# Convolution rows built in place in a ring of three, with squares over the finished row and a separate second product for q

## What was changed

Three row buffers replace two for k0, q0 and q_rest: the third is the memory that held the first products. The first product is now written into the row's own buffer, the GpSimd DMA adds the second product to it there, and VectorE's seven taps go on in the same place. The squares are written over the row that they read, not into junk buffers. The q0 tile's second product gets `ao_rest`, four slots which the junk of the squares had used, so it no longer waits for the DMA that reads `second_mem` for k0, nor k0's for q0's. The wait for the squares of an earlier row moves from VectorE's first tap (two rows back) to ScalarE's first product (three rows back). The squares of an even k0 row move from ahead of `take_pairs(r, 1)` to behind `take_pixels("k0", r, (2, 3))`.

```diff
--- before.py
+++ after.py
@@ -205,9 +205,6 @@
         ao_main, ao_rest = sb("ao_main", [P, OWN, W]), sb("ao_rest", [P, OWN, W])
         result = sb("result", [P, 2, 6, W])
         second_mem = sb("second_mem", [P, 8, W])
-        junk_more = sb("junk_more", [P, 2, W])
-        junk_spare = logits_mem[:, 4 * W:6 * W].rearrange("p (s w) -> p s w", w=W)
-        junk = [ao_rest[:, s] for s in range(4)] + [junk_more[:, s] for s in range(2)] + [junk_spare[:, s] for s in range(2)]
 
         u_start = {m: PAD * sum(U_RING[n] * SLOTS[n] for n in STAGE1[:i]) for i, m in enumerate(STAGE1)}
         u = {m: u_mem[:, u_start[o]:u_start[o] + U_RING[o] * SLOTS[m] * PAD].rearrange("p (q s w) -> p q s w", q=U_RING[o], w=PAD)
@@ -216,19 +213,23 @@
         def two(first, n):
             return [conv_mem[:, first:first + n], conv_mem[:, first + n:first + 2 * n]]
 
-        conv = {"k0": two(0, 8), "q0": two(16, 4), "q_rest": two(24, 2), "k_rest": [conv_mem[:, 28:36]] * 2,
+        result_slots = result[:, :, :, :].rearrange("p q s w -> p (q s) w")
+        q_rest_mem = logits_mem[:, 0:4 * W].rearrange("p (s w) -> p s w", w=W)
+        third_row = {"k0": result_slots[:, 0:8], "q0": result_slots[:, 8:12], "q_rest": q_rest_mem[:, 0:2]}
+        conv = {"k0": two(0, 8) + [third_row["k0"]], "q0": two(16, 4) + [third_row["q0"]],
+                "q_rest": two(24, 2) + [third_row["q_rest"]], "k_rest": [conv_mem[:, 28:36]],
                 "v0": two(0, 8), "v_rest": two(16, 4)}
 
-
-
-        result_slots = result[:, :, :, :].rearrange("p q s w -> p (q s) w")
-        q_rest_products = logits_mem[:, 0:4 * W].rearrange("p (s w) -> p s w", w=W)
-        first_mem = {"k0": result_slots[:, 0:8], "q0": result_slots[:, 8:12], "q_rest": q_rest_products[:, 0:2],
-                     "v0": qk_mem[:, 2 * HEADS * W:].rearrange("p (s w) -> p s w", s=8), "v_rest": conv_mem[:, 32:36]}
-        second = {"k0": second_mem[:, :, :], "q0": second_mem[:, 0:4], "q_rest": q_rest_products[:, 2:4]}
+        def conv_row(m, r):
+            return conv[m][r % len(conv[m])]
+
+        first_mem = {"v0": qk_mem[:, 2 * HEADS * W:].rearrange("p (s w) -> p s w", s=8), "v_rest": conv_mem[:, 32:36]}
+        second = {"k0": second_mem[:, :, :], "q0": ao_rest[:, :, :], "q_rest": q_rest_mem[:, 2:4]}
 
         def first(m, r):
-            return first_mem[RING_OF[m] if r < 2 else m]
+            if m in STAGE1:
+                return conv_row(m, r)
+            return third_row[RING_OF[m]] if r < 2 else first_mem[m]
 
         k0_t = qk_mem[:, 0:2 * P * CHUNKS].rearrange("p (x c s) -> p x c s", x=2, s=CHUNKS)
         k_rest_t = [qk_mem[:, 2 * P * CHUNKS:2 * C * CHUNKS].rearrange("p (x c s) -> p x c s", x=2, s=CHUNKS),
@@ -268,7 +269,7 @@
         weights_scaled, bias_ready, pads_zeroed, diag_made = sem("weights_scaled"), sem("bias_ready"), sem("pads_zeroed"), sem("diag_made")
         x_loaded = [sem("x_loaded0"), sem("x_loaded1")]
         u_ready, u_evac = sem("u_ready"), sem("u_evac")
-        first_made = {m: sem(f"first_made_{m}") for m in first_mem}
+        first_made = {m: sem(f"first_made_{m}") for m in DVE_TILES + STAGE2}
         second_made = {m: sem(f"second_made_{m}") for m in DVE_TILES}
         second_added = {m: sem(f"second_added_{m}") for m in DVE_TILES}
         taps_done = {m: sem(f"taps_done_{m}") for m in NAMES}
@@ -540,7 +541,7 @@
                             s, half = 4 * (j % 2) + a, j // 2
                         else:
                             s, half = a, j
-                        mm = pe.transpose(small_bank(f)[:, P * a:P * (a + 1)], conv[m][r % 2][:, s, P * half:P * (half + 1)], ident[:, :])
+                        mm = pe.transpose(small_bank(f)[:, P * a:P * (a + 1)], conv_row(m, r)[:, s, P * half:P * (half + 1)], ident[:, :])
                     mm.then_inc(small_ready, 1)
 
             def rest_to_pixels(r):
@@ -550,7 +551,7 @@
                 bank = small_bank(f).rearrange("p (x e l c) -> p x l e c", x=2, e=2, l=2)
                 for half in range(2):
                     for l in range(2):
-                        mm = pe.transpose(bank[:, half, l], conv["q_rest"][r % 2][:, l, P * half:P * (half + 1)], ident[:, :])
+                        mm = pe.transpose(bank[:, half, l], conv_row("q_rest", r)[:, l, P * half:P * (half + 1)], ident[:, :])
                 mm.then_inc(small_ready, 1)
 
             def pairs_to_pixels(r, e):
@@ -785,7 +786,7 @@
                     act.wait_ge(squared, n)
                 for s in slots:
                     slot = FIRST_SLOT[tile] + s
-                    ins = act.activation(junk[s], conv[tile][r % 2][:, s, :], ACT.Square,
+                    ins = act.activation(conv_row(tile, r)[:, s, :], conv_row(tile, r)[:, s, :], ACT.Square,
                                          accum_out=sq_part[:, slot, at:at + 1])
                 ins.then_inc(squared, 1)
 
@@ -796,18 +797,19 @@
                     act.wait_ge(scores_done, ROWS1)
                     act.wait_ge(small_ready, small_index["k_rest", ROWS1 - 2, 1, 1] + 1)
                     act.wait_ge(squared, squared_at["set1", ROWS1 - 2])
-                elif r or m in STAGE2:
-                    tile, step = (m, r - 1) if r else (RING_OF[m], ROWS1 - 1)
-                    act.wait_ge(taps_done[tile], tap_count(tile, step, FIRST_ON_DVE[tile]))
+                elif m in STAGE2 and r == 0:
+                    used(act, RING_OF[m], ROWS1 - 3)
+                elif m in STAGE2:
+                    act.wait_ge(taps_done[m], tap_count(m, r - 1, FIRST_ON_DVE[m]))
+                elif r >= 3:
+                    used(act, m, r - 3)
                 act.activation(first(m, r), u[m][:, g % 4, :, 0:W], ACT.Identity, scale=taps[:, i, 0:1]).then_inc(first_made[m], 1)
 
             def second_tap(m, r):
                 g, i = first_set(m) + r, NAMES.index(m)
 
-                before = {"k0": [("q0", r)], "q0": [("k0", r + 1)], "q_rest": [("q_rest", r)]}[m]
-                for tile, steps in before:
-                    if steps:
-                        act.wait_ge(second_added[tile], DMA * steps)
+                if r:
+                    act.wait_ge(second_added[m], DMA * r)
                 act.activation(second[m], u[m][:, g % 4, :, 1:1 + W], ACT.Identity, scale=taps[:, i, 1:2]).then_inc(second_made[m], 1)
 
             def begin_products(tiles, r):
@@ -853,9 +855,10 @@
                     end_products(DVE_TILES, r + 2)
                 take_u(groups[1])
                 if even:
-                    square("k0", r)
                     take_pairs(r, 1)
                 take_pixels("k0", r, (2, 3))
+                if even:
+                    square("k0", r)
                 if r + 2 == ROWS1:
                     first_tap("v0", 0)
                 take_u(groups[2])
@@ -1063,7 +1066,7 @@
             def tap(m, r, k):
 
                 g, (dy, dx) = first_set(m) + r, TAPS[k]
-                acc = before = conv[m][r % 2]
+                acc = before = conv_row(m, r)
                 if k == FIRST_ON_DVE[m]:
                     before = first(m, r)
                     if m in DVE_TILES:
@@ -1075,8 +1078,6 @@
                         dve.wait_ge(v_stored[m][r % 2], (DMA if m == "v0" else 2 * DMA) * (r // 2))
                     elif m in STAGE2:
                         used(dve, RING_OF[m], ROWS1 - 2 + r)
-                    elif r >= 2:
-                        used(dve, m, r - 2)
                 else:
                     dve.wait_ge(taps_done[m], tap_count(m, r, k - 1))
                 if dx == 0 and (dy == 2 or r == 0) or (k == FIRST_ON_DVE[m] and r == 0):
```

## The computation

```python
def _L0_conv_ref(x, qkv_w, dw_w, proj_w, temperature):      # x is already group-normalised
    qkv = jnp.einsum('oc,bchw->bohw', qkv_w, x)              # 1x1 convolution, 192 -> 576 channels
    qkv = depthwise_conv_3x3(qkv, dw_w)                      # 9 taps per channel, padding SAME
    q, k, v = jnp.split(qkv, 3, axis=1)                      # each reshaped to (b, 8 heads, 192, -1)
    q = _l2norm(q); k = _l2norm(k)                           # needs the sum of squares of each row
    attn = softmax(jnp.einsum('bhcn,bhdn->bhcd', q, k) * temperature)
    out = jnp.einsum('bhcd,bhdn->bhcn', attn, v)
    return jnp.einsum('oc,bchw->bohw', proj_w, out.reshape(b, c, h, w))

return x + _L0_conv_ref(_gn(x), ...)
```

## Where the time went without the edit

| | us |
|---|---|
| median of 3 runs (1891.32 to 1901.68) | 1895.41 |
| the profiled execution's own time | 1895.49 |
| its span on the slowest core (core 7) | 1893.7 |
| busy in the span: PE / DVE / ACT | 1422.7 / 1514.6 / 1025.7 |
| stretch 300 to 1330 us (stage 1), busy: PE / DVE / ACT | 880.94 / 841.62 / 745.40 |
| stretch 1400 to 1890 us (stage 2), busy: PE / DVE / ACT | 387.07 / 428.16 / 179.04 |
| DMA share in those two stretches | 0.45 / 0.93 |
| granted TensorE clock in those two stretches | 0.96 / 0.89 |

### One profiled run, no edit

How to read it: one execution, slowest core, us unless ns; L and a number is a source line. 1 busy time by engine, 2 the same in 40 slices (tenths; PEclk the granted TensorE clock), 3 DMA queues, 4 the chain that set the end, 5 groups by cost and what they waited for, 6 DMA issues and landing times.

```text
span 1893.7 us, 20700 instructions; the slowest of 8 cores (1869.4 to 1893.7 us)
## 1 busy us (share of the span) xinstructions
PE 1422.7 (75%) x7706; PEld 693.1 (37%) x7706; DVE 1514.6 (80%) x1189; ACT 1025.7 (54%) x2411; POOL 133.3 (7%) x145
## 2 busy tenths in 40 slices
PE   0003578888888888888888888888883788888896
PEld 0002124444344344344354444344440433333342
DVE  6775376788788788778878888788768999999990
ACT  0001347777676676676686686686763244333331
POOL 0000000000000000000000000000000011011111
PEclk9999799999999999999998999999996799999998
DMA  9996534443444444534544544544354699999998
GB/s 313 340 342 158 115 76 99 106 106 78 106 100 83 107 91 91 109 81 94 116 92 79 120 99 78 113 101 82 94 141 123 180 255 293 292 273 300 279 270 229
DMA packets 174436, 293.74 MB, mean 155 GB/s; under 512 B 10080, under 2 KB 151200, under 8 KB 165120
## 3 DMA queue, kind: packets, MB, share of 16 engines
q1 hardware_dynamic: 132144, 196.72, 37.8%
q0 software_dynamic: 26064, 70.53, 20.0%
q10 hardware_dynamic: 16128, 25.17, 4.1%
HBM read 183.32 MB, written 50.34 MB: 123 GB/s over the span
## 4 chain that ended last, share of the span: by engine, by line
ACT 26%; DMA 25%; PE 21%; DVE 19%; issue 8%; SPq 1%; ACTq 0%; POOL 0%; DVEq 0%; POOLq 0%
DVE conv_mem L1085 16%; DMA result<-second_mem 15%; PE psum L498 11%; DMA u_mem<-x_k 6%; ACT ao_rest L788 6%; PE psum L503 6%; ACT u_mem L734 5%; ACT second_mem L811 4%; ACT logits_mem L788 2%; ACT qk_mem L747 2%; DVE qk_mem L1000 2%; ACT result L802 2%; PE psum L543 1%; ACT junk_more L788 1%; DMA x_ring<-x_k 1%
## 5 line engine op out<-in xcount | busy, mean ns | idle before, releaser
L1085 DVE SCALAR_TENSOR_TENSOR conv_mem<-u_mem,taps,conv_mem 128x1024 f32<-128x1024 f32 (+2 forms) x814 | 1202.0, 1549 | 32.8 <-ACT u_mem L734 31.8
L498 PE MATMUL psum<-x_ring,w_main 128*128 128x512 f32 (+2 forms) x1512 | 446.1, 599 | 179.0 <-ACT u_mem L734 138.6
L734 ACT ACTIVATE u_mem<-psum,u_bias 128x512 f32<-128x512 f32 (+1 forms) x412 | 247.7, 657 | 335.9 <-PE psum L503 319.6
L1085 DVE SCALAR_TENSOR_TENSOR conv_mem<-u_mem,taps,result 128x2048 f32<-128x2048 f32 x68 | 123.5, 1817 | 216.9 <-ACT ao_rest L788 136.4
L498 PEld LDWEIGHTS psum<-x_ring,w_main 128*128 128x128 f32 (+2 forms) x1512 | 144.3, 154 | 384.2 <-issue 160.9
L503 PE MATMUL psum<-x_ring,w_rest 64*128 64x512 f32 (+2 forms) x1512 | 245.5, 600 | 0.0
L582 PE MATMUL psum<-qk_mem 128*96 128x192 f32 (+1 forms) x960 | 170.5, 338 | 18.5 <-ACT ao_main L760 18.5
L525 PE MATMUL psum<-u_mem,pair_diag 64*64 64x512 f32 x1536 | 172.2, 592 | 1.5 <-ACT u_mem L734 1.5
L582 PEld LDWEIGHTS psum<-qk_mem 128*96 128x96 f32 x960 | 158.4, 178 | 40.5 <-ACT ao_main L760 22.0
L788 ACT ACTIVATE ao_rest<-conv_mem 128x256 f32<-128x256 f32 x384 | 157.8, 442 | 1.5
L1000 DVE BATCH_NORM_STATS2 qk_mem<-u_mem 128x6 f32<-128x512 f32 x192 | 116.2, 679 | 40.9 <-DMA u_mem<-x_k 40.9
(11 more groups left out here) (109 smaller groups left out, 1124.0 us busy)
## 6 DMA issues: line engine op xcount, KB each, us to landing
u_mem<-x_k SPq DMA_DIRECT2D x23, 2048.0 KB, 19.7
x_ring<-x_k SPq DMA_DIRECT2D x34, 1024.0 KB, 10.2
result<-second_mem POOLq DMA_DIRECT2D x32, 1024.0 KB, 7.8
x_ring<-x_v SPq DMA_DIRECT2D x18, 1024.0 KB, 12.6
x_ring<-x_k SPq DMA_DIRECT2D x68, 256.0 KB, 10.9
result<-second_mem POOLq DMA_DIRECT2D x32, 512.0 KB, 4.7
v_rows<-conv_mem SPq DMA_DIRECT2D x16, 1024.0 KB, 10.8
a_rows<-conv_mem ACTq DMA_DIRECT2D x15, 768.0 KB, 11.4
```

The source lines that it names most:

```text
L498: pe.matmul(to, w_main[:, c:c + width], x_ring[:, x_set % 2, s:s + 2 * chunks - 1:2, :], start=True, stop=False)
L734: ins = act.activation(rows, bank, ACT.Identity, bias=u_bias[:, i:i + 1])
L1085: dve.scalar_tensor_tensor(acc, u[m][:, (g + dy) % 4, :, dx:dx + W], taps[:, i, k:k + 1], before, ALU.mult, ALU.add).then_inc(taps_done[m], 1)
```

## Forecast, written ahead of the run

Stage 1 was taken to be bound by TensorE and ScalarE handing banks to each other. 3.6 us per even row, 16 times, is 58 us, plus 2 us from odd rows: 1895.4 - 60 gives 1835 us, range 1812 to 1862.

## Timing with the edit

Change in run time: -3.3%.

The changed kernel is faster: its time is 0.9674 of the kernel before's, 95% interval [0.9605, 0.9743]. Of its six executions three, at 1826.88, 1835.14 and 1844.47 us, enter this ratio; the other three, at 1912 to 1997 us, ran with one die at a lower granted clock and are left out. So the gain is 62 us (0.0326 x 1898.26) on the first chip and 82 us (0.0430 x 1908.8) on the second.

The account below looks back on a forecast made before the run.

Parts of the forecast that it names:

- TensorE and ScalarE set the pace, VectorE's wait for squares costs nothing: Stage 1: TensorE and ScalarE handing banks to each other set the pace; ending VectorE's 135.0 us wait alone gains about nothing.
- TensorE's 4.32 us wait shrinks by about 3.3 us: Even rows, stage 1: TensorE's wait for the pair eviction falls from 4.32 to about 1 us.
- Perhaps 1.6 us more, as the four matmuls behind the stall ran slow: Even rows: TensorE's four matmuls after its wait took 3.58 us against 1.98 elsewhere; perhaps 1.6 us to gain.
- The squares' new place gives back 1 to 2 us per even row: Even rows: k0 squares now precede the q0 evictions, so the 0.97 us wait at L565 grows to about 2 to 3.
- ScalarE would be ready for the pairs in time: Even rows: with q0's own buffer and the squares moved, ScalarE is ready before TensorE makes the pairs, at 935.04 us.
- Net 3.6 us per even row, and 2 us in all from the odd rows: Stage 1: 3.6 us net per even row, 16 times, 58 us; 2 us more from shorter stalls of odd rows.
- The start of stage 2 shifts along unchanged: Passage to stage 2: it hangs on the last ScalarE and TensorE steps, so it moves earlier with no change in length.
- The number of instructions and the DMA bytes stay: Whole kernel: the change alters neither the instruction count nor the bytes moved by DMA.

## Review

### Why the prediction was right, and where its steps were not

The main cause: the second-product buffer that k0 and q0 shared. With a buffer of its own for q0's second product, and the squares' junk partly in bfloat16 to make room for it, the kernel took 1805.5 us where it had taken 1896.5, ratio 0.9515. Before, ScalarE stood 2.9 to 4.5 us in each even row, 3.7 on average, for the DMA that read k0's second product; behind that came the eviction for which TensorE stood 3.5 us on average. Without the stall TensorE stands 0.77 us there, and its lower clock costs it an estimated 1.0 us of two rows where it had cost 3.3 (half of the time that the trace has at 1.2 GHz, core 7).

The prediction said 1835 us, 60 us less; measured were 62 us (ratio 0.9674) and, in a second comparison on another chip, 82 us (0.9570). Step by step, with the means of twelve even rows of core 7 (before, with the change):

- "TensorE and ScalarE set the pace, VectorE's wait for squares costs nothing." Right, and shown from both sides. With three row buffers alone, which end this wait, the ratio was 0.9998 [0.9974, 1.0021]: VectorE then waited 137.6 us for second products where it had waited 153.2 us for squares. The change with two row buffers and this wait kept gained 79 us. The prediction's reason was a little too strong: besides TensorE's 0.8 us, ScalarE too had waited for VectorE once, 3.5 us.
- "TensorE's 4.32 us wait shrinks by about 3.3 us." The mechanism is right, the size was read from the longest wait of 13. In rows of that kind it shrank by 3.55 us (4.32 to 0.77); on average by 2.75 (3.52 to 0.77).
- "Perhaps 1.6 us more, as the four matmuls behind the stall ran slow." Right: 3.58 to 1.88 us in the row shown, 1.69 us on average for all the work behind the wait. The granted clock in these matmuls was 0.51 before and 1.00 after, so the wait had cost TensorE its higher clock as well.
- "The squares' new place gives back 1 to 2 us per even row." Right in size: the wait at the q0 evictions grew by 0.83 us, and the stretch from there to the scores by another 0.61 us, since in half of these rows TensorE ran at its lower clock there. But the prediction counted the move, together with the buffer, as a reason why ScalarE would be ready for the pairs in time, and this step failed. The buffer alone already brings the pair eviction ahead of the pairs. Beside it the move only costs: 1819.3 us against 1805.5 on one chip, 0.9570 against 0.9497 on the other, 14 us both times. Only on the kernel with the shared buffer does it help, by 25 us (0.9867), since there it shortens the chain behind the stall.
- "Net 3.6 us per even row, and 2 us in all from the odd rows." Too small. Two rows went from 71.3 to 65.5 us on core 7, 5.9 us, and by 4.9 us on the typical core. The terms that the prediction had come to 2.75 + 1.69 - 1.44 = 3.0. The other 2.9 lie where it had no term or nearly none: 1.12 us in the score matmuls, which took 7.1 us in ten of twelve even rows before and 5.4 in ten of twelve now, at the higher clock; 0.81 us between the two pair convolutions, mostly waits for input rows that no longer occur; and 0.95 us from the scores to the next even row, 0.70 of it waits. For this last stretch, which holds the odd row, the prediction had 2 us in all sixteen; they are 15.
- "The start of stage 2 shifts along unchanged." Failed by 4 us. From the start of the last pair convolution of stage 1 to VectorE's second row of v were 54.1 us on every core before (core 7: 1355.9 to 1410.0), and 58.0 to 59.6 us with the change (core 7: 1265.5 to 1323.5). The squares' new place brings this: with the buffer alone the stretch stays 54.1 on every core, and where nothing but the squares was moved it is 58.3 to 59.6. Before, the eight squares of that last even row were made while TensorE was still at the pairs, and ScalarE's first v product began 7.8 us after the start of the pairs. Moved, they stand between the evictions and that product, which begins after 11.0 us, and VectorE waits for it.
- "The number of instructions and the DMA bytes stay." Right for the bytes (293.74 MB) and for the counts of the compute engines; the total fell from 20700 to 20604.

So the sum of 60 us came close to 62 in the first comparison through errors of opposite sign, which is luck: stage 1 gained more, the squares' place took back more in the passage to stage 2, and in the profiled execution the slowest core was a disturbed one. From its first to its last pair convolution core 7 gained 82.5 us, and 84.0 us in all (1893.7 to 1809.7); the slowest core with the change was core 1, 23.6 us behind, with a granted clock of 0.79 to 0.85 between 740 and 930 us, where two rows took up to 73.6 us. The third row buffer does not bring this stretch: in a second profile of the changed kernel no core has it in stage 1, and the ratios agree with and without that buffer (0.9570 and 0.9584, and 0.9497 and 0.9515 with the squares in their old place). Nor does the change seem to bring it: the kernel before, on the second chip, had an execution in which cores 6 and 7 had a mean clock of 0.926 and the other six 0.938 to 0.948. What sets it off stays open.

Most of the 14 us that the move of the squares costs is found. As medians of the eight cores, first to last pair convolution took 992.1 us with the buffer alone and 1000.5 with the squares moved as well, and the passage to stage 2 54.1 and 58.3: 12.6 us together. The two kernels also differ in where the squares are written, but eight squares take 3.3 us either way, and the longer wait and passage are there too where only the place was changed. The last 1 to 2 us stay open; the length of stage 2 differs by up to 15 us between the cores of one execution.

### What to carry to other kernels

- When two products take turns in one buffer and a DMA reads it between them, the in-order engine that fills it stands until the transfer has landed (here 3.7 us on average, of 7.8 us from issue to landing), and everything behind it in its program comes late. The Trainium skill, Perfetto Trace Analysis, section "Optimization Strategy" under "Identifying Performance Opportunities", reads a gap that repeats at the same place as a possible sign of too few buffers; the traces agree, with 2.9 to 4.5 us in each even row, ended by 4 KB per partition.
- Idle time of an engine is worth its length only if nobody upstream sets its pace. VectorE had 153 us of it in 800; freeing it changed the name of the wait and not the time.
- Two cures for one wait do not add up. Try each alone: here the better one was the buffer without the reordering that came with it.
- Price a wait from its mean over many rows and over several cores. The row shown had the longest wait of 13, and the slowest core the longest rows of eight.

### What was not expected of the hardware

A wait of 4.32 us cost TensorE 1.70 us more in the four matmuls after it (3.58 against 1.88 us, granted clock 0.51 against 1.00), beside the wait itself: a third of what the wait was worth in all. The clock was still 1.00 in the wait and for the first 1.0 us of work after it. Shorter waits could be followed by the lower clock as well: with the change, behind the same wait of 1.79 us, the stretch up to the scores took 6.2 us in six of twelve rows and 7.2 to 7.7 in the other six (granted clock 0.50 from 690.0 to 691.8 us in one of these). And in one execution two cores of eight (0 and 1) ran stage 1 at a granted clock of 0.79 to 0.85 for about 190 us while core 2 on the same die had 0.99 to 1.00.
